# Gated attention block with 64 routed experts: rows dispatched to places per expert, weight ring of eight, head stacks over all partitions

**Profile.** One profiled execution on the slowest core, in us unless ns is written; L12 is line 12 of the kernel. 1 busy time (PEld: TensorE's weight loads), 2 busy tenths in 40 slices (PEclk: granted clock), 3 DMA queues, 4 the chain that ended last, 5 costly groups with the idle time before them and its releaser, 6 DMA issues.

```text
span 509.3 us, 9192 instructions
## 1 busy us (share of the span) xinstructions
PE 395.4 (78%) x2891; PEld 297.2 (58%) x2891; DVE 288.1 (57%) x630; ACT 190.9 (37%) x419; POOL 245.9 (48%) x304
## 2 busy tenths in 40 slices
PE   1824759898988979998998768797878888868517
PEld 0314546565656656554467657686767667757415
DVE  6524745666866757234865555465655565652056
ACT  3141014454644546551111434343433444433333
POOL 8223700005335144335012787777778878777500
PEclk9965556978979989999997999898989999999959
DMA  7465620422404322012011566566656666766386
GB/s 272 87 196 157 164 59 3 94 51 50 99 21 93 77 43 94 25 42 72 2 51 33 180 190 206 174 213 190 200 193 203 202 195 199 215 203 191 91 340 239
DMA packets 35197, 68.90 MB, mean 135 GB/s; under 512 B 6827, under 2 KB 22964, under 8 KB 34206
## 3 DMA queue, kind: packets, MB, share of 16 engines
q1 hardware_dynamic: 28062, 53.46, 35.7%
q0 software_dynamic: 6336, 14.96, 9.4%
q10 hardware_dynamic: 768, 0.08, 0.1%
HBM read 55.00 MB, written 15.47 MB: 138 GB/s over the span
## 4 chain that ended last, share of the span: by engine, by line
DMA 34%; PE 30%; issue 12%; POOL 11%; DVE 5%; SPq 3%; ACT 2%; POOLq 1%; ACTq 1%; DVEq 0%
DMA k_st<-k_parts 13%; DMA rows<-tokens,g_idx 11%; POOL routed L543 8%; PE b L1015 5%; PE score L1032 5%; PE b L1048 3%; POOL rows L536 3%; PE b L987 3%; DMA y<-routed 2%; DMA q_parts<-low 2%; DMA g_sb<-in_g_ffn 2%; PE score L1135 2%; PE b L1144 2%; DMA q_st<-nm 2%; PE b L999 2%
## 5 line engine op out<-in xcount | busy, mean ns | idle before, releaser
L819 DVE TENSOR_REDUCE mx<-b 128x2 f32<-128x512 f32 x128 | 85.8, 687 | 51.1 <-PE b L1015 50.1
L543 POOL DMA_INDIRECT routed<-y_sb,s_idx x66 | 86.9, 1316 | 33.4 <-issue 16.4
L536 POOL DMA_INDIRECT rows<-tokens,g_idx x66 | 73.5, 1114 | 49.5 <-DVE s_idx L892 31.6
L1015 PE MATMUL b<-k_st,q_st 96*128 96x256 f32 x256 | 70.5, 380 | 27.0 <-DMA k_st<-k_parts 23.5
L630 ACT ACTIVATE probs<-score 128x1024 f32<-128x1024 f32 x64 | 65.4, 1024 | 63.8 <-PE score L1032 63.8
L882 DVE TENSOR_TENSOR onehot<-iota_w,picked 128x1024 f16<-128x1024 f16 x66 | 80.2, 1215 | 2.7 <-issue 1.4
L1015 PEld LDWEIGHTS b<-k_st,q_st 96*128 96x128 f32 x256 | 48.7, 241 | 51.0 <-DMA k_st<-k_parts 25.3
L1135 PE MATMUL score<-xe,w_sb 128*96 128x128 f32 x528 | 72.5, 283 | 0.4 <-ACT xe L648 0.4
L1135 PEld LDWEIGHTS score<-xe,w_sb 128*96 128x96 f32 x528 | 68.5, 171 | 5.8 <-issue 0.4
L899 DVE SCALAR_TENSOR_TENSOR hs<-th,score 96x256 f32<-96x256 f32 x66 | 27.5, 417 | 65.9 <-ACT th L655 65.7
L1032 PE MATMUL score<-q_st,k_st 98*128 98x256 f32 x256 | 48.9, 321 | 5.1 <-DMA q_st<-nm 5.1
(11 more groups left out here) (176 smaller groups left out, 548.5 us busy)
## 6 DMA issues: line engine op xcount, KB each, us to landing
w_sb<-in_w SPq DMA_DIRECT2D x132, 192.0 KB, 2.8
y<-routed SPq DMA_DIRECT2D x8, 768.0 KB, 8.7
q_st<-q_parts SPq DMA_DIRECT2D x16, 288.0 KB
k_st<-k_parts SPq DMA_DIRECT2D x8, 288.0 KB
k_st<-k_parts SPq DMA_DIRECT2D x16, 144.0 KB
rows<-tokens,g_idx POOLq DMA_INDIRECT x66, 3.4
routed<-y_sb,s_idx POOLq DMA_INDIRECT x66, 3.7
x_sb<-in_x SPq DMA_DIRECT2D x1, 1024.0 KB, 5.0
```

The costliest lines, as they stand in the source:

```text
L536: pool.indirect_dma_start(out=rows[:, e.r % 4, :], out_offset=None, in_=tokens, in_offset=bass.IndirectOffsetOnAxis(ap=g_idx[:, e.r:e.r + ...
L543: pool.indirect_dma_start(out=routed, out_offset=bass.IndirectOffsetOnAxis(ap=s_idx[:, e.r:e.r + 1], axis=0), in_=y_sb[:, e.r % 4, :], in_ ...
L819: dve.tensor_reduce(mx[:, b % 2, :, h], bank[a % 2].rearrange("p (c s) -> p c s", c=TC), AX.X, ALU.max).then_inc(max_done, 1)
L1015: last = mm(bank[a % 2][:, c * T:(c + 1) * T], q_st[b % 3][0:AROWS, h, c * P:(c + 1) * P], k_st[b % 3][0:AROWS, h, :], start=True, stop=True)
```

**Old kernel.**

| | us |
|---|---|
| time, median of 3 runs (511.16 to 517.15) | 515.75 |
| span of the profiled execution | 509.3 |
| busy PE / DVE / ACT / POOL | 395.4 / 288.1 / 190.9 / 245.9 |
| first product of the first head | 43.5 |
| first product of the first expert tile | 273.0 |

**Computes.**

```python
x = x + tanh(g_xattn) * attention(layernorm(x), ctx)   # 16 heads of 8, 256 targets and sources, masked
n = layernorm(x)                                       # 1024 rows of 256
w, idx = top_k(softmax(n @ gate_w.T), 6)               # 64 experts, 6 per row, weights made to sum to 1
h = silu(einsum('th,eih->tei', n, w1))                 # 176 hidden
y = einsum('tei,ehi->teh', h, w2)
routed = sum of the row's six y, each by its weight
shared = (silu(g) * u) @ shared_down.T                 # g, u = split(n @ shared_gate_up.T), 352 each
x = x + tanh(g_ffn) * (routed + shared)
```

**Patch.**

- Each row, with its six experts and six result places behind it (268 numbers), is written by indirect DMA to the next free place of each of its experts in `slots`, batch by batch during the attention. The first 128 places of each expert are zeroed ahead.
- A tile then reads 128 consecutive places with a plain transfer; the one-hot compare, the inversion and the gather go. VectorE finds each place's result index from the row's tail.
- The weight ring has eight buffers in place of four, filled ahead from the last batch of the attention; an expert's weights are laid out as two transfers of 96 and 32 partitions.
- The stacks hold the parts at every eighth partition, over 128 partitions; two heads share a key column, and the key stack is half as long.
- Inputs of batches 0 and 1 are loaded first, and their projections alone go ahead of the heads; the others follow between heads. Some transfers are issued by ScalarE.
- Three banks in turn take the first products, and the shared expert has three chunks of up to 128 in place of four of 88.

```diff
-            sp.dma_start(x_sb[:, :, :], x).then_inc(ld_x, 16)
+            sp.dma_start(x_sb[:, 0:2, :], x[:, 0:2, :]).then_inc(ld_x[0], 16)
...
-                sp.dma_start(flatq[0:PART, :], qp).then_inc(use, 16)
-                sp.dma_start(flatq[PART:SROWS, :], qp).then_inc(use, 16)
-                sp.dma_start(flatk[0:PART, :], kp).then_inc(use, 16)
...
+            def load_k(b):
+                sp.wait_ge(parts_out[b // 2 * 2], PARTS_OUT[0])
+                kp = k_parts[b].rearrange("l (d u h) t -> u (l d) (h t)", u=2, h=HP)
+                for u in range(2):
+                    for n in range(2):
+                        sp.dma_start(k_lane(b % 3, 2 * u + n), kp[u, D * n:D * n + 2 * D]).then_inc(stack_in[b % 3], 16)
...
+            def load_expert(slot, e, done):
+                sp.dma_start(w_sb2[0:WA, slot, :], w_a[bass.ds(e, 1)].rearrange("o p n -> p (o n)")).then_inc(done, 16)
+                sp.dma_start(w_sb2[WA:P, slot, 0:W1], w_b[bass.ds(e, 1)].rearrange("o p n -> p (o n)")).then_inc(done, 16)
...
+            def load_rows(e):
...
+                start = over_start[e.v - E] if extra_tile else e.v * CAP
+                sp.dma_start(rows[:, r, :], slots[bass.ds(start, P), :]).then_inc(rows_in[r], 16)
...
+            sp.wait_ge(b_done, NP - 8)
+            for e in range(WR):
+                load_weights(Ex(0, e))
             sp.wait_ge(b_done, NP)
+            sp.wait_ge(dispatched, 16 * K * B)
+            for e in range(4):
+                load_rows(Ex(0, e))
...
+            def dispatch(b):
...
+                for k in range(K):
+                    pool.sem_inc(pool_steps, 1)
+                    pool.indirect_dma_start(
+                        out=slots, out_offset=bass.IndirectOffsetOnAxis(ap=slot_u[:, b, k:k + 1], axis=0),
+                        in_=xn[:, b, :], in_offset=None, bounds_check=E * CAP - 1,
+                        oob_is_err=False).then_inc(dispatched, 16)
...
-            experts(pool, [(0, scatter), (L_GATHER, gather)])
+            experts(pool, [(0, scatter)])
...
-            experts(dve, [(L_HOT, hot_rows), (L_IDX, indices), (L_S1, hidden)],
+            experts(dve, [(L_S1, hidden), (L_X, indices)], load_plan)
...
-            experts(pe, [(0, second_product), (L_S1, first_product), (L_X, transpose_rows), (L_INV, invert)],
+            experts(pe, [(0, second_product), (L_S1, first_product), (L_X, transpose_rows)])
```

More of the change, by code:

```diff
@@ L27, in build_gated_block @@
     ROOT = float(D) ** 0.5
[L28 to L32, removed]
+    HP = H // 2
+    LANES = 8
+    MASK_LANE = 4
+    AROWS = P - 2
+    RB = 4
     FAR = 8192
+    CAP = NT
+    RW = T + 2 * K
     es = ExitStack()
@@ L124, in build_gated_block @@
             for n in (2, 0, 1):
[L125 to L139, removed]
+                for name, st, heads in (("q_st", q_st, H), ("k_st", k_st, HP)):
+                    st[n] = attention.enter_context(nc.sbuf_tensor(f"{name}{n}", [P, heads, T], F32R))
+        s_h = sb("s_h", [P, SC, NT])
+        s_th = sb("s_th", [P, 2, 512])
+        w_sb2 = sb("w_sb2", [P, WR, W1 + 2 * T])
+        w1_sb = w_sb2[:, :, 0:W1].rearrange("p r (k i) -> p r k i", k=TC)
+        w2_sb = w_sb2[0:IC, :, W1:W1 + 2 * T].rearrange("p r (c t) -> p r c t", c=2)
+        rows = sb("rows", [P, 4, RW])
         xe = sb("xe", [P, 2, TC, P])
@@ L205, in build_gated_block @@
+        w_in = [sem(f"w_in{n}") for n in range(WR)]
         rows_in = [sem(f"rows_in{n}") for n in range(4)]
         y_out = [sem(f"y_out{n}") for n in range(4)]
-        (v_w, v_pick, v_hot, v_inv, v_idx, v_rows, v_x, v_xe, v_s1, v_th, v_hs, v_s2, v_y, v_out, v_free) = [
-            sem(f"over_{n}") for n in ("w", "pick", "hot", "inv", "idx", "rows", "x", "xe", "s1", "th", "hs", "s2", "y", "out",
-                                       "free")]
+        (v_w, v_idx, v_rows, v_x, v_xe, v_s1, v_th, v_hs, v_s2, v_y, v_out, v_free) = [
+            sem(f"over_{n}") for n in ("w", "idx", "rows", "x", "xe", "s1", "th", "hs", "s2", "y", "out", "free")]
@@ L247, in build_gated_block, with low_done @@
             events.setdefault(16 * b + BACK + 7, []).append(("router", b, 0))
+            if b < B - 1:
+                events.setdefault(16 * b + BACK + 19, []).append(("place", b, 0))
         STEPS = 16 * (B - 1) + BACK + 8
[L249 to L255, removed]
+        PARTS_OUT = (48, 32)
+        STACK_IN = 16 * 10
+        MAX_IN = 16 * 2
+        FULLS = 2
+        fulls_at = {5 + 2 * n: FULLS + n for n in range(B - FULLS)}
+        values_at = {8 + 2 * n: n for n in range(4)}
+        TANH_AT = 20
+        def low_done(j):
+            return (lows, j + 1) if j < 2 else (lows_p, j - 1)
+        RING = (0, 1, 7)
+        ring_uses, a_bank, t_bank = [], {}, {}
+        for a in range(STEPS):
+            if a < NA:
+                a_bank[a] = RING[len(ring_uses) % 3]
+                ring_uses.append(("head", a, 0))
+            for e in events.get(a, []):
+                t_bank[e] = 7
+                if a < NA:
+                    t_bank[e] = RING[len(ring_uses) % 3]
+                    ring_uses.append(e)
+        blanks_at = {6 + 4 * n: n for n in range(E // 4)}
+        up_at = {NA + 4 + 9 * j: j for j in range(SC)}
         DOWNS = STEPS - 8
         t_index = {e: n for n, e in enumerate(e for a in sorted(events) for e in events[a])}
-        L_PICK, L_HOT, L_INV, L_IDX, L_GATHER, L_X, L_S1 = 8, 7, 7, 6, 5, 3, 2
+        L_ROWS, L_LOAD, L_X, L_S1 = 6, WR - 1, 3, 2
         U = 8
-        LOOP = range(1, (E - L_PICK) // U)
+        LOOP = range(1, (E - 8) // U)
         class Ex:
@@ L273, in use, with experts @@
                 return self.q * (U // ring) + self.r // ring
[L277 to L283, removed]
+        def experts(eng, stages, over_values=None):
             def step(q, r, check):
@@ L411, in _ @@
-            for b in range(B - 3, B - 1):
-                send_tokens(b)
-            over = ()
+                load_masks(b)
+                load_k(b)
+                load_q(sp, b)
+            send_parts(sp, 0)
+            sp.wait_ge(aug, 4)
+            sp.dma_start(mask_rows, mask_hl[:, :, :].bitcast(F32)).then_inc(aug_out, 16)
+            sp.wait_ge(zeroed[0], 2)
+            load_k(0)
+            load_masks(0)
+            load_masks(1)
+            sp.wait_ge(stack_in[0], STACK_IN)
@@ new lines, in _ @@
+            load_k(1)
+            send_parts(sp, 2)
+            send_parts(sp, 3)
+            load_stacks(2)
+            for j in range(4, B):
+                send_parts(sp, j)
+            sp.dma_start(sgu_sb[:, :, :, :, :], sgu).then_inc(ld_shared, 16)
+            sp.dma_start(sd_sb[:, :, :], sd).then_inc(ld_shared, 16)
+            for b in range(3, B):
+                load_stacks(b)
+            over = []
+            def load_expert(slot, e, done):
+                sp.dma_start(w_sb2[0:WA, slot, :], w_a[bass.ds(e, 1)].rearrange("o p n -> p (o n)")).then_inc(done, 16)
+                sp.dma_start(w_sb2[WA:P, slot, 0:W1], w_b[bass.ds(e, 1)].rearrange("o p n -> p (o n)")).then_inc(done, 16)
@@ L424, in _ @@
-            sp.wait_ge(b_done, NP)
-            for e in range(3):
-                load_weights(Ex(0, e))
-            send_tokens(B - 1)
-            def load_later(e):
-                if not first(e, 3):
+                    sp.wait_ge(xpose, e.v - 3)
+                    sp.wait_ge(idx, e.v - 3)
+                extra_tile = isinstance(e.v, int) and e.v >= E
+                if extra_tile:
+                    sp.wait_ge(patched, 16 * (e.v - E + 1))
+                start = over_start[e.v - E] if extra_tile else e.v * CAP
@@ new lines, in load_rows, with load_plan @@
+                sp.dma_start(rows[:, r, :], slots[bass.ds(start, P), :]).then_inc(rows_in[r], 16)
+            over_start = []
+            def load_plan():
+                sp.wait_ge(plan_done, 1)
+                for i in range(OVER):
+                    e = sp.value_load(plan[0:1, i:i + 1], min_val=0, max_val=E - 1)
+                    c = sp.value_load(plan[0:1, NOV + i:NOV + i + 1], min_val=0, max_val=B)
+                    over.append(e)
+                    over_start.append(e * CAP + c * P)
@@ L431, in load_later, with weights_later @@
+            sp.wait_ge(b_done, NP - 8)
+            for e in range(WR):
+                load_weights(Ex(0, e))
+            sp.wait_ge(b_done, NP)
+            sp.wait_ge(dispatched, 16 * K * B)
+            for e in range(4):
+                load_rows(Ex(0, e))
+            def weights_later(e):
+                if not first(e, WR):
                     load_weights(e)
-            sp.wait_ge(plan_done, 1)
-            over = [sp.value_load(plan[0:1, i:i + 1], min_val=0, max_val=E - 1) for i in range(OVER)]
@@ L435, in _, with rows_later @@
-            experts(sp, [(3, load_later)])
+            def rows_later(e):
+                if not first(e, 4):
+                    load_rows(e)
```

(183 more changed lines are left out.)

622 lines of the change are left out of this document (317 added, 305 removed).

**Outcome.** The edit saved 20.0% of the run time.

The kernel after takes 410.85 us, median of 4 runs (407.63 to 414.59), against 514.04 us (511.16 to 517.15) for the kernel before beside it: a ratio of 0.8001, 95% interval 0.7927 to 0.8075. Every ratio here leaves out the runs that fell into a slower state, so it differs a little from the quotient of the medians. The profiled execution of after has a span of 412.8 us, the longest of its four (the others had 405.9 to 410.1 us), so its stages are 3 to 7 us too long in sum.

What follows compares the result with a forecast made beforehand. It took TensorE's waits for stacks to bound the attention and GpSimd the expert loop. From 515.75 us it subtracted 46 (loop), 15 (stretch before it) and 31 (head and stacks), giving 424; it predicted 422 us, range 396 to 454.

Steps and rivals of the forecast that it cites:

- The loop: Expert loop: without gather, compare and inversion, about 2.4 us a tile against 3.1, 66 tiles, minus 46 us.
- one stretch of 2.53 us: Expert loop before: TensorE from second product to second product, inversion included; without it 2.2 to 2.5 us was estimated.
- The DMA queues as the next limit: Expert loop: the queues, now carrying the rows too, would be near TensorE's limit of 2.2 to 2.5 us a tile.
- the slower case: Loop stays at 3.1 us a tile and 48 dispatch scatters delay stacks and experts: about 525 us; chance of slower 0.03.
- The stretch between the first up-projection after the attention and the first expert product: Between attention and expert loop: 35.3 us, where projections and last dispatch need about 20 us, minus 15 us.
- The head and the stacks: Kernel start and attention: earlier first scores and fewer later waits for stacks, together minus 31 us.
- inputs and stack of the first batches alone: Kernel start: loading these first should bring the first scores some 15 to 20 us forward.
- The later waits for stacks: Attention: stacks spread over all partitions should take most of TensorE's 12.9 us of waits after the longest one.
- The dispatch of six transfers per batch off the path: Attention: six dispatches per batch cost GpSimd about 10 us of a batch's 20 us, off the path.

**Why the prediction was right, and where it was not.**

The time, 410.85 us, lies in the range forecast (396 to 454 us), and the main cause is the one named: in the expert loop of the kernel before GpSimd set the pace with two indirect transfers a tile, a gather and a scatter. Taking only the gather off GpSimd brought the old kernel to 0.908 of its time (462.2 us), close to half of the whole change, and its loop from 207.5 to 157.7 us; putting a GpSimd gather back into the new kernel made its loop 180.0 us in place of 144.7. That the sum came within 3% (422 us forecast) is in part luck, as its errors cancel: the loop gained 17 us more than forecast and the head 6 us more, and the stretch between attention and loop 17 us less.

The steps of the forecast, one by one:

- **The loop, forecast at 2.4 us a tile and 46 us less.** The mechanism was right and the size was off: 2.19 us a tile and 62.8 us less. The forecast took 2.2 to 2.5 us for TensorE without the inversion from one stretch of 2.53 us; in the new trace an undisturbed tile takes 1.95 us, and GpSimd, busy 61 of 145 us, no longer holds it up. The forecast didn't have the weight ring in its sum. With a ring of four in the new kernel the loop takes 173.6 us and the kernel 444.06 us. So the gain beyond about 2.4 us a tile hangs on the weights being asked for early enough, as well as on the missing inversion.
- **The DMA queues as the next limit, and as the way in which the time could end slower.** They did become nearly full: a busy share of 0.96 in the loop at 253 GB/s, against 0.61 at 188 GB/s before. They could move more than they had moved in the old loop, so the slower case (about 525 us, a figure given without a sum) didn't come.
- **The stretch between the first up-projection after the attention and the first expert product, forecast at 20 us in place of 35.3, 15 us less.** This step failed. The 35.3 us were counted from 237.73 us, where a pair of the shared expert's down-projections starts and not an up-projection. From its first up-projection, at 242.4 us, the old kernel took 30.5 us; the new one took 32.1 us, 1.6 us more. The forecast added up TensorE's products at full speed and counted on the last batch's dispatch to run beside them. The dispatch did, but VectorE has about 9 us of tables, plan and additions in that stretch, TensorE idles 32.1 - 24.2 = 7.9 us, most of it waiting for VectorE, and its granted clock falls to 0.71 and 0.72 while two of the three up-projections run. The chain shows the price, half of one up-projection at the lower of TensorE's levels, 1.2 GHz, and half at the higher, 2.4 GHz:

```profile
219.60 3.34 PE score L1135 x4
222.94 1.73 PE b L1135 x4
```

With the tables moved behind the plan the stretch did not shrink (34.8 us), as the down-projections then waited 4.7 us for VectorE. What a shorter chain on VectorE would bring was not run.
- **The head and the stacks, forecast at 31 us less.** It was more: the first up-projection after the attention starts 36.6 us sooner (205.8 against 242.4 us), and the attention's last second product 40.6 us sooner (186.0 against 226.6 us). The reason was half right. The forecast gave 15 to 20 us to inputs and stack of the first batches alone, and the first product did come 18.5 us sooner, at 25.0 us in place of 43.5. But the inputs are not it: with all inputs loaded whole it came at 27.5 us, and the kernel took 411.97 us, which can't be told from 410.85. Nor is it a faster stack in the main: from the first load of the first batch's stacks to the first product took 13.0 us before and 11.1 us after. What moved is the start of that load, at 13.9 us in place of 30.4; how this splits between sending only the first parts, two issuing queues and the new order of the projections was not run. The later waits for stacks are gone, 12.9 us before and 0.5 us after, as forecast. But other waits took most of their place, and TensorE's idle time among the second products fell by only 1.4 us, from 12.2 to 10.8. The stage got 17.8 us shorter all the same, as TensorE was busy 16.4 us less, 3.6 of them because fewer up-projections fall into it, at a granted clock of 0.97 in place of 0.88. The forecast had no term for the clock, and how much of it is owed to the missing waits is not shown.
- **The dispatch of six transfers per batch off the path.** The transfers were: 48 of 997 ns each, between 104 and 221 us, and the first tile's rows had landed near 225 us, some 12 us before TensorE used them. The places they go to were not quite: TensorE waited 4.8 us in seven waits for VectorE to work them out.

**What to carry to other kernels.**

When an engine's transfers and the gaps before them fill a stretch completely, count what else can issue them: a gather whose rows were put in order beforehand becomes a plain transfer on another queue, and that alone, without the work of ordering them, made the loop 50 us shorter here. Before a loop is made faster, look at how many steps ahead its loads are issued and what stands ahead of them on their queue: with weights issued three tiles ahead in place of seven, behind row loads that wait for VectorE, the new loop took 29 us more. When two stretches are compared, check that both begin at the same instruction. And a sum of one engine's instructions is not the length of a stretch in which engines alternate; the fixed order of the other engine's small instructions is part of it.

**What the runs showed of the hardware.**

- A GpSimd indirect transfer beside a 16-bit two-input VectorE compare took up to 1.74 us in the rows looked at and 0.97 us alone, and ended 0.88 to 0.90 us after the compare in five cases out of five; with compare and inversion left out, the mean scatter fell from 1316 to 1015 ns.
- The loop moves the same bytes in three runs of nearly the same code, 144.7 us at 253 GB/s, 141.0 us at 260 GB/s and 136.1 us at 269 GB/s, each at a DMA busy share of 0.95 or 0.96. The share stays while the length differs by 6%, so the DMA engines were busy that much longer over the same bytes. Whether they set the loop's length, and what made the difference, was not found.
